# Rotary products ahead of the sums of squares, with the two tiles' squares taken in turn (Trainium2, one core)

## The chip, the core and the metric

The kernel runs on one core of a Trainium2 chip. Times are microseconds (us) on the device for the whole program. TensorE is PE in the rows, VectorE is DVE, ScalarE is ACT, GpSimd is POOL, SyncE is SP.

## What is computed

The input x has 8 sequences of 256 tokens with 128 features. Layer 0 is a spiking unit with a mixture of experts and layer 1 starts with an LSTM; that front takes the first quarter of the time and the change does not touch it. Behind it stands a transformer of 6 layers, cut here to its attention with 16 heads of 64:

```python
def attn_layer(x, Wqkv, qs, ksc, Wo):
    qkv = x @ Wqkv
    q, k, v = jnp.split(qkv, 3, -1)
    ...
    q = l2norm(q) * qs
    k = l2norm(k) * ksc
    q = q * cos * scale + rotate_half(q) * sin * scale
    k = k * cos * inv + rotate_half(k) * sin * inv
    out = local_attention(q, k, v)      # windows of 32, each sees itself and the one before
    return out.transpose(0, 2, 1, 3).reshape(b, n, INNER) @ Wo
```

Each attention is followed by a feed-forward layer with a layer norm and a Gelu. The scales qs and ksc are folded into the tables of cos and sin, so a query is rotated first and divided by its length after. The length needs the sum of squares over the 64 numbers of a head.

## The kernel before

The transformer works in 48 sequences n (6 layers of 8). One sequence is 4 units, g = 0 to 3, of 4 heads each. A unit handles 256 tokens as two tiles of 128 (j = 0, 1). Each engine runs a written-out program `unit(n, g)` for one unit after the other: 3 sequences unrolled, a rolled loop from n = 3 to 47, and 3 more unrolled to drain. Work on one unit is spread over the unit steps of the engines: projection and rotation in step u, scores and softmax in step u + 1, values and output projection in step u + 3. The feed-forward layer of an earlier sequence is spread in pieces over the same steps. All order between engines is by semaphores, and each engine runs its own instructions strictly in the order written.

The path of one unit in the rows of the profile:

- PE projects x into the PSUM banks p_qk[0] and p_qk[1] (`project`, L785), then the values into p_v (L796).
- ACT squares each bank into `sq` (L978, `copies_in`) and copies p_v out (L982). Then in the same step it copies oT (L1021), and the turned queries and keys qT, kT (L998, L1000), on which PE's scores wait. Later come the logarithm and exponential of the sums (L987, L991, `inverse_norms`), the exponential of the softmax (L1007), in steps g = 1 and 2 copies of the feed-forward layer (L1033), and in g = 3 the Gelu with two table loads (L1068, L1069).
- DVE's `rotate` takes per tile a sum of squares (L1132), the product with cos (L1139) and the two halves of the product with sin (L1144, L1145). After the second sum the sums are clamped (L1142), which frees ACT for the logarithm. In step g = 1 four operations of the layer norm's inverse deviation (L1190, L1193, L1196, L1201) are set between these. In g = 3 the next sequence is copied in (L1108, L1109). Then come `norms` (L1151, L1153, L1155), `softmax` (L1161, L1165), the residual sums (L1181, L1215, L1207), and `sums` (L1172, L1174).
- POOL adds the cos and sin products of each tile (L1256), multiplies by the inverse length (L1262), and divides the softmax (L1285). At the head of step g = 0 it has two operations of the feed-forward layer (L1272, L1278).

The bank p_qk[j] may be written again only when its last reader is done. Before, that was the rotation, through the semaphore rot_ok.

Of the kernel before, what the change touches and what calls it, by code (L numbers as in the profile page):

```python
# [8 lines left out]
ALU = mybir.AluOpType  # L9
ACT = mybir.ActivationFunctionType  # L10
AX = mybir.AxisListType
# [8 lines left out]
LAYERS, HEADS, HD, WIN = 6, 16, 64, 32  # L20
# [4 lines left out]
TILES = T // 128  # L25
# [530 lines left out]
def transformer(nc, io, x, x1):  # L556
# [4 lines left out]
    with ctx:  # L561
        def sb(name, shape, dt=F32):
            return ctx.enter_context(nc.sbuf_tensor(name, shape, dt))

        def sem(name):
            return ctx.enter_context(nc.semaphore(name))
# [21 lines left out]
        sq = sb("t_sq", [128, TILES, QK])  # L588
        ss = sb("t_ss", [128, TILES, 2 * GH])
# [32 lines left out]
        def bank(name):  # L622
            return ctx.enter_context(nc.psum_tensor(name, [128, 512], F32))

        p_qk = [bank("p_qk0"), bank("p_qk1")]
# [7 lines left out]
        xs_ok, qk_mm, v_mm, sq_ok, v_ok = sem("xs_ok"), sem("qk_mm"), sem("v_mm"), sem("sq_ok"), sem("v_ok")  # L633
        vp_ok = [sem(f"vp_ok{g}") for g in range(GROUPS)]
        rot_ok, ss_ok, ln_ok, er_ok, n_ch, rn_ok = (
            sem("rot_ok"), sem("ss_ok"), sem("ln_ok"), sem("er_ok"), sem("n_ch"), sem("rn_ok"))
# [15 lines left out]
        def whole(n):  # L652
            return isinstance(n, int)

        def live(n):

            return not whole(n) or 0 <= n < NS

        def has(n, g, back):

            return not whole(n) or 0 <= 4 * n + g - back < 4 * NS

        def loads(n, back):

            return (n - back) // B + 1 if whole(n) else (n + (B - back)) >> 3

        def layer(n):
            if whole(n):
                return n // B
            return nc.s_assert_within(n >> 3, 0, LAYERS - 1, skip_runtime_bounds_check_because="n is below LAYERS * B")  # L670
# [28 lines left out]
        def _(sp):  # L699
# [24 lines left out]
            for s in (in_wo, in_ln, in_w1, in_w2):  # L724
                load({name: 0 for _, _, name in small}, s)
# [46 lines left out]
        def _(pe):  # L772
# [3 lines left out]
            def project(n, g):  # L776
                if g == 0:
                    pe.wait_ge(xs_ok, n + 1)
                    pe.wait_ge(in_w, 16 * loads(n, 0))
                base = g * GC if whole(n) else ((n >> 3) & 1) * (GROUPS * GC) + g * GC  # L780
                before = has(n, g, 1)
                for j in range(TILES):
                    if before:
                        pe.wait_ge(rot_ok, (4 * n + g) * TILES + j - TILES + 1)
                    pe.matmul(p_qk[j][:], xs[:, j * 128:(j + 1) * 128], wqkv[:, bass.ds(base, QK)],  # L785
                              start=True, stop=True).then_inc(qk_mm, 1)
                if has(n, g, 3):
                    values_ready(n, g)
                if before:
                    pe.wait_ge(v_ok, 4 * n + g)  # L790
                    if g == 2 and live(n - 2):
                        pe.wait_ge(up_ok, FCH * (n - 2) + 1)
                    if g == 1 and live(n - 3):
                        pe.wait_ge(ffn_ok, n - 2)
                for j in range(TILES):
                    last = pe.matmul(p_v[:, j * VC:(j + 1) * VC], xs[:, j * 128:(j + 1) * 128],  # L796
                                     wqkv[:, bass.ds(base + QK, VC)], start=True, stop=True)
                last.then_inc(v_mm, 1)
# [38 lines left out]
            def values_ready(n, g):  # L837
                u = 4 * n + g - 3
                pe.wait_ge(vp_ok[(g + 1) % GROUPS], 32 * n + 32 if g == 3 else 32 * n)
                if has(n, g, 4):  # L840
                    pe.wait_ge(oT_ok, u)
                pe.wait_ge(pT_ok, u + 1)
                pe.wait_ge(sub_ok, min(u + 2, 4 * NS) if whole(n) else u + 2)
# [124 lines left out]
        def _(act):  # L968
# [2 lines left out]

            def copies_in(n, g):
                u = 4 * n + g
                for j in range(TILES):
                    act.wait_ge(qk_mm, u * TILES + j + 1)
                    if has(n, g, 1):
                        act.wait_ge(ss_ok, u)
                    act.activation(sq[:, j, :], p_qk[j][:], ACT.Square).then_inc(sq_ok, 1)  # L978
                act.wait_ge(v_mm, u + 1)
                if live(n - 1):  # L980
                    act.wait_ge(pv_mm, u - 3)
                act.activation(vn[:, g, :, :].rearrange("p j c -> p (j c)"), p_v[:], ACT.Copy).then_inc(v_ok, 1)  # L982

            def inverse_norms(n, g):
                u = 4 * n + g
                act.wait_ge(ss_ok, u + 1)
                act.activation(lns[:], ss[:], ACT.Ln, scale=RS * RS).then_inc(ln_ok, 1)  # L987
                act.wait_ge(ln_ok, u + 1)
                if has(n, g, 1):
                    act.wait_ge(rn_ok, u)  # L990
                act.activation(ers[:], lns[:], ACT.Exp, scale=-0.5).then_inc(er_ok, 1)  # L991
# [103 lines left out]
        def _(dve):  # L1095
# [18 lines left out]
            def rotate(n, g):  # L1114
                u = 4 * n + g
                lay = layer(n) * (TILES * 256)
                if has(n, g, 1):
                    dve.wait_ge(qkn_ok, u * TILES)
                for j in range(TILES):
                    dve.wait_ge(sq_ok, u * TILES + j + 1)  # L1120
                    if j == 0 and has(n, g, 1):
                        dve.wait_ge(er_ok, u)
                    q = p_qk[j][:].rearrange("p (k h d) -> p k h d", k=2, h=GH)
                    c = cosp[:, j, :].rearrange("p (k h d) -> p k h d", k=2, h=GH)
                    s = sinp[:, j, :].rearrange("p (k h d) -> p k h d", k=2, h=GH)

                    def table(which, d0, d1):
                        t = tab[:, bass.ds(lay + j * 256 + which * 128, 128)].rearrange("p (k d) -> p k d", k=2)
                        return t[:, :, d0:d1].unsqueeze(2).broadcast_to([128, 2, GH, d1 - d0])

                    def squares():
                        return dve.tensor_reduce(ss[:, j, :], sq[:, j, :].rearrange("p (h d) -> p h d", d=HD), AX.X, ALU.add)  # L1132

                    last = j == TILES - 1
                    ins = squares()
                    if last:
                        ins.then_inc(n_ch, 1)
                    inverse_deviation(n, g, 2 * j)
                    dve.tensor_tensor(c, q, table(0, 0, HD), ALU.mult)  # L1139
                    if last:  # L1140
                        dve.wait_ge(n_ch, 3 * u + 1)
                        dve.tensor_scalar(ss[:], ss[:], 1e-24, None, ALU.max).then_inc(ss_ok, 1)  # L1142
                    inverse_deviation(n, g, 2 * j + 1)
                    dve.tensor_tensor(s[:, :, :, 0:32], q[:, :, :, 32:64], table(1, 0, 32), ALU.mult)  # L1144
                    dve.tensor_tensor(s[:, :, :, 32:64], q[:, :, :, 0:32], table(1, 32, 64), ALU.mult).then_inc(rot_ok, 1)  # L1145

            def norms(n, g):

# [34 lines left out]
            def inverse_deviation(n, g, k):  # L1183


                if g == 1 and live(n - 2):
                    m = n - 2
                    if k == 0:
                        dve.wait_ge(erv_ok, m + 1)
                        dve.tensor_tensor(nv[:], erv[:], erv[:], ALU.mult).then_inc(nv_ch, 1)  # L1190
                    if k == 1:
                        dve.wait_ge(nv_ch, 3 * m + 1)
                        dve.scalar_tensor_tensor(nv[:], nv[:], -0.5, var[:], ALU.mult, ALU.mult).then_inc(nv_ch, 1)  # L1193
                    if k == 2:
                        dve.wait_ge(nv_ch, 3 * m + 2)
                        dve.scalar_tensor_tensor(nv[:], nv[:], 1.5, erv[:], ALU.add, ALU.mult).then_inc(nv_ch, 1)  # L1196
                    if k == 3:
                        dve.wait_ge(nv_ch, 3 * m + 3)
                        if live(n - 3):
                            dve.wait_ge(xn_ok, m)  # L1200
                        dve.tensor_tensor(xh[:], xc[:], nv[:], ALU.mult).then_inc(xh_ok, 1)  # L1201
# [189 lines left out]
```

## Time and profile before

| | before |
|---|---|
| median of 3 runs | 2691.63 us (2691.36 to 2694.03) |
| the profiled execution, its own time | 2692.66 us |
| its span | 2690.8 us |
| busy share of the span: PE, DVE, ACT, POOL | 84%, 77%, 54%, 47% |
| granted TensorE clock in the loop | 0.98 of full speed |
| one sequence, 1507.35 to 1548.73 us: PE, DVE, ACT, POOL busy | 35.61, 34.90, 26.40, 24.84 of 41.38 us |

Busy shares are averages over the whole program. The transformer begins at 657.0 us with the first copy of L1108. In the rolled loop every sequence looks like every other one, so one sequence is read closely and multiplied. A bracket behind a row of the timeline is the idle time of the engine ahead of it and who ended it.

### The profile page before, as it was taken

What the parts mean: (1) busy time and instruction counts of PE and PEld (TensorE: products, weight loads), DVE (VectorE), ACT (ScalarE), POOL (GpSimd) and SP (SyncE); (2) the same over time, 40 slices, a digit from 0 to 9 for tenths busy, and PEclk for the clock granted to TensorE, in tenths of its full rate; (3) what the DMA queues carried; (4) which work ended last, traced back from release to release, by engine and by line L of the source; (5) the groups of instructions that cost most, each with busy time, mean ns of one, the idle gap of its engine ahead of it and who ended that gap; (6) DMA issues with size and microseconds to landing.
All of it is one profiled execution on the core that took longest, in us unless ns stands there. A gap on an engine that the chain in (4) does not pass through costs nothing.

```text
span 2690.8 us, 101304 instructions
## 1 busy us (share of the span) xinstructions
PE 2264.6 (84%) x38761; PEld 1665.3 (62%) x38761; DVE 2084.2 (77%) x6272; ACT 1441.8 (54%) x3309; POOL 1277.7 (47%) x1346
## 2 busy tenths in 40 slices
PE   5888888873888888888988888888888898888885
PEld 3766767762665666666656666666666666666663
DVE  4666666654988888888888888888888888888883
ACT  1222222221566666666666666666666666666664
POOL 3000000002655655656556556565565655655652
PEclk9555555555999999999999999999999999999997
DMA  1000000002100011000110001100011000110000
GB/s 65 3 3 3 3 3 3 2 2 86 30 26 21 22 31 51 23 22 23 54 29 20 24 20 55 28 24 24 20 52 32 20 24 20 32 30 22 20 24 20
DMA packets 44965, 68.48 MB, mean 25 GB/s; under 512 B 14804, under 2 KB 22668, under 8 KB 43664
## 3 DMA queue, kind: packets, MB, share of 16 engines
q1 hardware_dynamic: 43648, 65.42, 7.9%
q8 instruction: 95, 1.56, 0.2%
q10 hardware_dynamic: 1168, 1.06, 0.1%
q14 instruction: 54, 0.44, 0.1%
HBM read 21.37 MB, written 1.05 MB: 8 GB/s over the span
## 4 chain that ended last, share of the span: by engine, by line
DVE 41%; issue 18%; ACT 11%; PE 2%; ACTq 1%; DVEq 1%; POOL 1%; SPq 0%; DMA 0%; POOLq 0%
DVE t_nt L1153 5%; DVE t_ss L1132 5%; DVE t_ssub L1165 5%; DVE t_smax L1161 5%; DVE t_cosp L1139 4%; ACT t_sq L978 4%; DVE t_sinp L1145 4%; DVE t_sinp L1144 4%; DVE t_nt L1151 2%; DVE t_xs L1109 2%; ACT L1069 2%; DVE t_ss L1142 2%; ACT t_fa L1033 1%; ACT t_fg L1033 1%; DVE t_nv L1190 1%
## 5 line engine op out<-in xcount | busy, mean ns | idle before, releaser
L1256 POOL TENSOR_TENSOR t_cosp<-t_cosp,t_sinp 128x512 f32<-128x512 f32 x384 | 487.3, 1269 | 514.4 <-DVE t_sinp L1145 514.4
L1262 POOL TENSOR_TENSOR t_qkn<-t_cosp,t_rn 128x512 f32<-128x512 f32 x384 | 392.4, 1043 | 96.6 <-DVE t_rn L1155 96.6
L1132 DVE TENSOR_REDUCE t_ss<-t_sq 128x8 f32<-128x512 f32 x384 | 261.2, 680 | 217.0 <-ACT t_sq L978 208.8
L785 PE MATMUL p_qk<-t_wqkv,t_xs 128*128 (+1 forms) x768 | 372.4, 608 | 49.2 <-DVE t_xs L1109 29.4
L1007 ACT ACTIVATE t_prob<-t_ssub 128x512 f32<-128x512 f32 x192 | 121.0, 630 | 447.4 <-DVE t_ssub L1165 447.4
L538 POOL TENSOR_TENSOR hs<-h,halves 128x8 f32 (+1 forms) x256 | 53.8, 210 | 547.2 <-DVE h L434 547.2
L288 PEld LDWEIGHTS p_gates<-hp,whp 128*128 128x128 bf16 x6144 | 197.3, 105 | 161.5 <-DVE hp L432 121.9
L288 PE MATMUL p_gates<-hp,whp 128*128 128x8 bf16 x6144 | 211.4, 169 | 94.3 <-DVE hp L432 82.1
L1285 POOL TENSOR_TENSOR t_prob<-t_prob,t_pinv 128x512 f32<-128x512 f32 x192 | 200.4, 1044 | 182.3 <-DVE t_pinv L1174 182.3
L1139 DVE TENSOR_TENSOR t_cosp<-p_qk,t_tab 128x512 f32<-128x512 f32 x384 | 261.0, 680 | 0.0
L785 PEld LDWEIGHTS p_qk<-t_wqkv,t_xs 128*128 128x128 f32 x768 | 144.8, 194 | 172.6 <-issue 157.8
L796 PEld LDWEIGHTS p_v<-t_wqkv,t_xs 128*128 128x128 f32 x768 | 143.0, 191 | 141.1 <-issue 116.3
L796 PE MATMUL p_v<-t_wqkv,t_xs 128*128 (+1 forms) x768 | 202.8, 387 | 23.6 <-DVE hs L1215 20.4
L893 PE MATMUL p_b<-t_oT,t_wo 128*128 128x256 f32 x768 | 220.3, 411 | 0.8 <-issue 0.8
L978 ACT ACTIVATE t_sq<-p_qk 128x512 f32<-128x512 f32 x384 | 208.2, 595 | 21.2 <-PE p_qk L785 20.6
L331 ACT ACTIVATE th<-p_gates 128x32 f32<-128x32 f32 x256 | 50.6, 198 | 297.4 <-PE p_gates L288 297.4
L857 PEld LDWEIGHTS p_so<-t_pT,t_vp 64*64 64x64 f32 x6144 | 163.1, 134 | 66.1 <-issue 66.1
L857 PE MATMUL p_so<-t_pT,t_vp 64*64 64x32 f32 x6144 | 195.7, 222 | 2.3 <-DVE t_ssub L1165 2.2
L879 PE MATMUL p_so<-t_kT,t_qT 64*32 64x64 f32 x12288 | 196.8, 224 | 0.0
L857 PE MATMUL p_so<-t_pT,t_vn 64*64 64x32 f32 x6144 | 191.9, 219 | 0.0
L879 PEld LDWEIGHTS p_so<-t_kT,t_qT 64*32 64x32 f32 x12288 | 164.9, 108 | 42.4 <-issue 42.4
L857 PEld LDWEIGHTS p_so<-t_pT,t_vn 64*64 64x64 f32 x6144 | 164.3, 135 | 0.0
(174 smaller groups left out, 5210.0 us busy)
## 6 DMA issues: line engine op xcount, KB each, us to landing
t_vp<-t_vn SPq DMA_DIRECT2D x192, 192.0 KB, 2.4
t_wqkv<-in_wqkv SPq DMA_DIRECT2D x6, 1536.0 KB, 7.7
t_vp<-t_vn SPq DMA_DIRECT2D x192, 32.0 KB, 2.0
t_wo<-in_wo SPq DMA_DIRECT2D x6, 512.0 KB, 3.7
t_w<-in_w SPq DMA_DIRECT2D x6, 342.0 KB, 3.3
w<-in_e_w SPq DMA_DIRECT2D x2, 1024.0 KB
t_w<-in_w SPq DMA_DIRECT2D x6, 171.0 KB
xT<-in_xT SPq DMA_DIRECT2D x4, 256.0 KB, 6.4
```

The source lines that it names most:

```text
L288: last = pe.matmul(p_gates[j // SG][:, col:col + B], whp[:, w, g * 128:(g + 1) * 128], hp[:, k, :], start=False, stop=(k == 2), skip_group ...
L785: pe.matmul(p_qk[j][:], xs[:, j * 128:(j + 1) * 128], wqkv[:, bass.ds(base, QK)], start=True, stop=True).then_inc(qk_mm, 1)
L796: last = pe.matmul(p_v[:, j * VC:(j + 1) * VC], xs[:, j * 128:(j + 1) * 128], wqkv[:, bass.ds(base + QK, VC)], start=True, stop=True)
L857: last = pe.matmul(p_o[64 * par:64 * par + 64, r, at:at + WIN], v[rows, s, j, h * HD:(h + 1) * HD], pT[rows, (g + 1) % 2, 2 * par + hp, (2 ...
L879: last = pe.matmul(p_s[q * WIN:(q + 1) * WIN, par, col:col + 2 * WIN], qT[rows, hp, t:t + WIN], kT[rows, hp, t:t + 2 * WIN], start=False, ...
L893: last = pe.matmul(p_b[:, 0:T], wo[:, (2 * (g - 3) + hp) % 8, :], oT[:, hp, :], start=(hp == 0), stop=(hp == 1))
L978: act.activation(sq[:, j, :], p_qk[j][:], ACT.Square).then_inc(sq_ok, 1)
L1132: return dve.tensor_reduce(ss[:, j, :], sq[:, j, :].rearrange("p (h d) -> p h d", d=HD), AX.X, ALU.add)
L1139: dve.tensor_tensor(c, q, table(0, 0, HD), ALU.mult)
L1256: pool.tensor_tensor(cosp[:, j, :], cosp[:, j, :], sinp[:, j, :], ALU.add).then_inc(add_ok, 1)
L1262: pool.tensor_tensor(qkn[:, j, :].rearrange("p (h d) -> p h d", d=HD), cosp[:, j, :].rearrange("p (h d) -> p h d", d=HD), rn[:, j, :].unsq ...
L1285: pool.tensor_tensor(p, p, pinv[:].unsqueeze(2).broadcast_to([128, 2 * GH, 2 * WIN]), ALU.mult).then_inc(prob_ok, 1)
```

## The change

In `rotate` DVE no longer begins a tile with its sum of squares. It takes the three products of tile 0 as soon as PE has projected it, then the three of tile 1, then the sum of tile 1, that of tile 0, and the clamp. ACT squares tile 1 first, copies p_v, and squares tile 0 after DVE has rotated it. So one bank is never read by ACT and DVE at once: DVE reads tile 1 only after ACT's square of it, and ACT reads tile 0 only after DVE's products. PE waits for the square of tile 0 and for the rotation of tile 1 before it writes the banks again. The operations of the inverse deviation keep to their tiles, at other places between the products.

```diff
@@ -780,8 +780,10 @@
                 base = g * GC if whole(n) else ((n >> 3) & 1) * (GROUPS * GC) + g * GC
                 before = has(n, g, 1)
                 for j in range(TILES):
-                    if before:
-                        pe.wait_ge(rot_ok, (4 * n + g) * TILES + j - TILES + 1)
+                    if before and j == 0:
+                        pe.wait_ge(sq_ok, (4 * n + g) * TILES)
+                    if before and j == 1:
+                        pe.wait_ge(rot_ok, (4 * n + g) * TILES)
                     pe.matmul(p_qk[j][:], xs[:, j * 128:(j + 1) * 128], wqkv[:, bass.ds(base, QK)],
                               start=True, stop=True).then_inc(qk_mm, 1)
                 if has(n, g, 3):
@@ -971,15 +973,16 @@
 
             def copies_in(n, g):
                 u = 4 * n + g
-                for j in range(TILES):
-                    act.wait_ge(qk_mm, u * TILES + j + 1)
-                    if has(n, g, 1):
-                        act.wait_ge(ss_ok, u)
-                    act.activation(sq[:, j, :], p_qk[j][:], ACT.Square).then_inc(sq_ok, 1)
+                act.wait_ge(qk_mm, u * TILES + 2)
+                if has(n, g, 1):
+                    act.wait_ge(ss_ok, u)
+                act.activation(sq[:, 1, :], p_qk[1][:], ACT.Square).then_inc(sq_ok, 1)
                 act.wait_ge(v_mm, u + 1)
                 if live(n - 1):
                     act.wait_ge(pv_mm, u - 3)
                 act.activation(vn[:, g, :, :].rearrange("p j c -> p (j c)"), p_v[:], ACT.Copy).then_inc(v_ok, 1)
+                act.wait_ge(rot_ok, u * TILES + 1)
+                act.activation(sq[:, 0, :], p_qk[0][:], ACT.Square).then_inc(sq_ok, 1)
 
             def inverse_norms(n, g):
                 u = 4 * n + g
@@ -1117,9 +1120,10 @@
                 if has(n, g, 1):
                     dve.wait_ge(qkn_ok, u * TILES)
                 for j in range(TILES):
-                    dve.wait_ge(sq_ok, u * TILES + j + 1)
-                    if j == 0 and has(n, g, 1):
-                        dve.wait_ge(er_ok, u)
+                    if j == 0:
+                        dve.wait_ge(qk_mm, u * TILES + 1)
+                    else:
+                        dve.wait_ge(sq_ok, u * TILES + 1)
                     q = p_qk[j][:].rearrange("p (k h d) -> p k h d", k=2, h=GH)
                     c = cosp[:, j, :].rearrange("p (k h d) -> p k h d", k=2, h=GH)
                     s = sinp[:, j, :].rearrange("p (k h d) -> p k h d", k=2, h=GH)
@@ -1128,21 +1132,18 @@
                         t = tab[:, bass.ds(lay + j * 256 + which * 128, 128)].rearrange("p (k d) -> p k d", k=2)
                         return t[:, :, d0:d1].unsqueeze(2).broadcast_to([128, 2, GH, d1 - d0])
 
-                    def squares():
-                        return dve.tensor_reduce(ss[:, j, :], sq[:, j, :].rearrange("p (h d) -> p h d", d=HD), AX.X, ALU.add)
-
-                    last = j == TILES - 1
-                    ins = squares()
-                    if last:
-                        ins.then_inc(n_ch, 1)
+                    dve.tensor_tensor(c, q, table(0, 0, HD), ALU.mult)
                     inverse_deviation(n, g, 2 * j)
-                    dve.tensor_tensor(c, q, table(0, 0, HD), ALU.mult)
-                    if last:
-                        dve.wait_ge(n_ch, 3 * u + 1)
-                        dve.tensor_scalar(ss[:], ss[:], 1e-24, None, ALU.max).then_inc(ss_ok, 1)
-                    inverse_deviation(n, g, 2 * j + 1)
                     dve.tensor_tensor(s[:, :, :, 0:32], q[:, :, :, 32:64], table(1, 0, 32), ALU.mult)
                     dve.tensor_tensor(s[:, :, :, 32:64], q[:, :, :, 0:32], table(1, 32, 64), ALU.mult).then_inc(rot_ok, 1)
+                    inverse_deviation(n, g, 2 * j + 1)
+                if has(n, g, 1):
+                    dve.wait_ge(er_ok, u)
+                dve.tensor_reduce(ss[:, 1, :], sq[:, 1, :].rearrange("p (h d) -> p h d", d=HD), AX.X, ALU.add)
+                dve.wait_ge(sq_ok, u * TILES + 2)
+                dve.tensor_reduce(ss[:, 0, :], sq[:, 0, :].rearrange("p (h d) -> p h d", d=HD), AX.X, ALU.add).then_inc(n_ch, 1)
+                dve.wait_ge(n_ch, 3 * u + 1)
+                dve.tensor_scalar(ss[:], ss[:], 1e-24, None, ALU.max).then_inc(ss_ok, 1)
 
             def norms(n, g):
```

Line numbers behind the edit shift: in the changed kernel the cos product is L1135, the sin products L1137 and L1138, the sums L1142 (tile 1) and L1144 (tile 0), the clamp L1146, the squares L979 (tile 1) and L985 (tile 0).

DVE, in the rolled loop, the rotation of step g = 2, before (p_qk0 and p_qk1 are the banks of the two tiles):

```order
L1132 TENSOR_REDUCE t_ss<-t_sq 128x8
L1139 TENSOR_TENSOR t_cosp<-p_qk0,t_tab 128x512
L1144 TENSOR_TENSOR t_sinp<-p_qk0,t_tab 128x8x32
L1145 TENSOR_TENSOR t_sinp<-p_qk0,t_tab 128x8x32
L1120 REGISTER_ALU
L1132 TENSOR_REDUCE t_ss<-t_sq 128x8
L1139 TENSOR_TENSOR t_cosp<-p_qk1,t_tab 128x512
L1141 ISA
L1142 TENSOR_SCALAR t_ss<-t_ss 128x16
L1144 TENSOR_TENSOR t_sinp<-p_qk1,t_tab 128x8x32
L1145 TENSOR_TENSOR t_sinp<-p_qk1,t_tab 128x8x32
```

and in the changed kernel:

```order
L1135 TENSOR_TENSOR t_cosp<-p_qk0,t_tab 128x512
L1137 TENSOR_TENSOR t_sinp<-p_qk0,t_tab 128x8x32
L1138 TENSOR_TENSOR t_sinp<-p_qk0,t_tab 128x8x32
L1135 TENSOR_TENSOR t_cosp<-p_qk1,t_tab 128x512
L1137 TENSOR_TENSOR t_sinp<-p_qk1,t_tab 128x8x32
L1138 TENSOR_TENSOR t_sinp<-p_qk1,t_tab 128x8x32
L1142 TENSOR_REDUCE t_ss<-t_sq 128x8
L1143 REGISTER_ALU
L1144 TENSOR_REDUCE t_ss<-t_sq 128x8
L1145 ISA
L1146 TENSOR_SCALAR t_ss<-t_ss 128x16
```

The six products now stand together and the two sums and the clamp behind them; the three small operations of `norms` follow in both.

ACT, in the same loop, step g = 2, from the squares to the exponential of the sums, before:

```order
L975 ISA
L978 ACTIVATE t_sq<-p_qk0 128x512
L975 REGISTER_ALU
L978 ACTIVATE t_sq<-p_qk1 128x512
L979 REGISTER_ALU
L982 ACTIVATE t_vn<-p_v 128x512
L1021 ACTIVATE t_oT<-p_so 128x2x4x64
L998 ACTIVATE t_qT<-p_a 128x512
L1000 ACTIVATE t_kT<-p_b 128x2x256
L987 ACTIVATE t_lns<-t_ss 128x16
L991 ACTIVATE t_ers<-t_lns 128x16
```

and in the changed kernel:

```order
L976 ISA
L979 ACTIVATE t_sq<-p_qk1 128x512
L980 REGISTER_ALU
L983 ACTIVATE t_vn<-p_v 128x512
L984 REGISTER_ALU
L985 ACTIVATE t_sq<-p_qk0 128x512
L1024 ACTIVATE t_oT<-p_so 128x2x4x64
L1001 ACTIVATE t_qT<-p_a 128x512
L1003 ACTIVATE t_kT<-p_b 128x2x256
L990 ACTIVATE t_lns<-t_ss 128x16
L994 ACTIVATE t_ers<-t_lns 128x16
```

One square has moved behind the copy of p_v, and oT, qT and kT stand behind it.

## Rows read from the trace of the kernel before

**Rows 1.** One line of the kernel: all copies of L1108 in the rolled loop.

```profile
L1108 DVE COPY t_xs<-hs x45: 271/273/276, 806.9 to 2630.3; 64x256 f32 x45
```

**Rows 2.** Waits of DVE in the rolled loop: us in total, times, longest.

```profile
DVE t_ss L1132 <- ACT t_sq L978: 202.7, 176, 3.1
```

**Rows 3.** Timeline of DVE over one sequence: start, length, engine, line, idle before.

```profile
1507.35 0.69 DVE L1132 TENSOR_REDUCE t_ss<-t_sq 128x8 f32<-128x512 f32 x1 [0.29 <-ACT t_sq L978]
...
1512.86 0.18 DVE L1151 SCALAR_TENSOR_TENSOR t_nt<-t_ers 128x16 f32<-128x16 f32 x1
...
1513.37 0.68 DVE L1161 TENSOR_REDUCE t_smax<-p_so 128x8 f32<-128x512 f32 x1
...
1519.54 0.69 DVE L1132 TENSOR_REDUCE t_ss<-t_sq 128x8 f32<-128x512 f32 x1 [3.14 <-ACT t_sq L978]
...
1525.02 0.68 DVE L1161 TENSOR_REDUCE t_smax<-p_so 128x8 f32<-128x512 f32 x1
...
1528.96 0.69 DVE L1132 TENSOR_REDUCE t_ss<-t_sq 128x8 f32<-128x512 f32 x1 [0.82 <-ACT t_sq L978]
...
1532.09 1.12 DVE L1196 SCALAR_TENSOR_TENSOR t_nv<-t_nv,t_erv 128x256 f32<-128x256 f32 x1
...
1536.60 0.68 DVE L1161 TENSOR_REDUCE t_smax<-p_so 128x8 f32<-128x512 f32 x1
...
1539.92 0.69 DVE L1132 TENSOR_REDUCE t_ss<-t_sq 128x8 f32<-128x512 f32 x1 [0.29 <-ACT t_sq L978]
1540.52 0.68 DVE L1139 TENSOR_TENSOR t_cosp<-p_qk,t_tab 128x512 f32<-128x512 f32 x1
...
1541.78 0.67 DVE L1132 TENSOR_REDUCE t_ss<-t_sq 128x8 f32<-128x512 f32 x1
...
1543.49 0.41 DVE L1145 TENSOR_TENSOR t_sinp<-p_qk,t_tab 128x256 f32<-128x256 f32 x1
...
1544.02 1.26 DVE L1153 SCALAR_TENSOR_TENSOR t_nt<-t_nt,t_ss 128x16 f32<-128x16 f32 x1
...
1545.40 0.68 DVE L1161 TENSOR_REDUCE t_smax<-p_so 128x8 f32<-128x512 f32 x1
...
1548.22 0.20 DVE L1174 RECIPROCAL t_pinv<-t_psm 128x8 f32<-128x8 f32 x1
```

**Rows 4.** Timeline of POOL in the same sequence.

```profile
1518.05 1.81 POOL L1278 TENSOR_TENSOR t_fh<-t_fa,t_fg 114x768 f32<-114x768 f32 x1
...
1539.71 1.05 POOL L1285 TENSOR_TENSOR t_prob<-t_prob,t_pinv 128x512 f32<-128x512 f32 x1 [0.91 <-DVE t_pinv L1174]
...
1543.98 1.26 POOL L1256 TENSOR_TENSOR t_cosp<-t_cosp,t_sinp 128x512 f32<-128x512 f32 x1 [0.77 <-DVE t_sinp L1145]
```

**Rows 5.** Timeline of ACT in the same sequence.

```profile
1510.15 0.41 ACT L1052 ACTIVATE t_xf<-hs 64x255 f32 x1
...
1514.81 0.63 ACT L1007 ACTIVATE t_prob<-t_ssub 128x512 f32<-128x512 f32 x1 [3.16 <-DVE t_ssub L1165]
...
1518.91 1.09 ACT L978 ACTIVATE t_sq<-p_qk 128x512 f32<-128x512 f32 x2
...
1541.97 0.59 ACT L1000 ACTIVATE t_kT<-p_b 128x512 f32<-128x512 f32 x1
1543.28 0.22 ACT L987 ACTIVATE t_lns<-t_ss 128x16 f32<-128x16 f32 x1 [0.72 <-DVE t_ss L1142]
1543.53 0.22 ACT L991 ACTIVATE t_ers<-t_lns 128x16 f32<-128x16 f32 x1
```

**Rows 6.** Timeline of PE in the same sequence.

```profile
1535.23 1.11 PE L909 MATMUL p_v<-t_xn,t_w 128*114 128x256 f32 x4 [1.40 <-ACT t_xn L1042]
...
1537.04 1.88 PE L785 MATMUL p_qk<-t_wqkv,t_xs 128*128 x4
...
1542.97 0.99 PE L879 MATMUL p_so<-t_kT,t_qT 64*32 64x64 f32 x64
...
1545.72 0.59 PE L785 MATMUL p_qk<-t_wqkv,t_xs 128*128 x1
```

## The prediction, made before the changed kernel ran

> **What bounds the kernel now.** I began with the page's span and shares (the table above), where no engine is full, and went on to the regularity of the transformer: the copies of line 1108 come once per sequence, 45 in the rolled loop, at 806.9 to 2630.3 us, so one sequence of four units takes 1823.4/44 = 41.4 us and the loop is two thirds of the span [rows 1]. The list of waits shows one large wait of DVE in that loop: 202.7 us in 176 waits of the sum of squares (L1132) for ACT's square (L978), 1.15 us per unit [rows 2]. DVE's timeline of one sequence then gives a ledger [rows 3]. I call W the wait ahead of a unit's first instruction, A the stretch from there to the softmax maximum (L1161), B the stretch from the maximum to the end of the reciprocal (L1174). For g = 3, 0, 1, 2:
>
> - W = 0.29, 3.14, 0.82, 0.29, sum 4.54 (the brackets).
> - A = 1513.37 - 1507.35 = 6.02; 1525.02 - 1519.54 = 5.48; 1536.60 - 1528.96 = 7.64; 1545.40 - 1539.92 = 5.48; sum 24.62.
> - B = 3.03, 3.12, 3.03, 3.02 (next start less its wait, less the maximum), sum 12.20.
>
> Together 41.36 us. DVE carries the loop, but PE is hardly looser: in unit g = 2 the projection starts at 1537.04 and the next one at 1545.72, 8.68 us for a unit that takes DVE 8.81 [rows 6]. So the change is priced on DVE and then checked against PE's round.
>
> **The change, part by part.** No arithmetic is removed: the same instructions in another order.
>
> *The wait W.* The first products of a unit now need only the projection of tile 0, which is ready early: unit g = 3's projection starts at 1545.72 and DVE turned to that unit at 1548.42 at the earliest, 2.7 us later; a tile's two passes take about 1 us. W falls to about 0.05 in every unit. What was late is next needed at tile 1: its square must be there 1.26 us later (from L1139 at 1540.52 to 1541.78, three products [rows 3]). For g = 1, 2, 3 the waits were 0.82 at most, so this is covered. For g = 0 it is not; see below.
>
> *The port stall.* L1153 touches 16 numbers per partition and takes 1.26 us: it starts just after POOL's addition of tile 1 (1543.98, 1.26 us) and ends with it [rows 3, 4]. In g = 1 the stall falls on L1196 instead (1.12 us), in g = 3 on one of the copies that feed the next sequence. In the new order the two sums of squares lie beside that addition. A sum is not held: L1132 at 1519.54 took its usual 0.69 us while POOL ran L1278 from 1518.05 to 1519.86 [rows 3, 4]. The Trainium skill, "SBUF — State Buffer", section "Who interferes with whom", says the same, that tensor_reduce never contends on trn2.
>
> *What is newly exposed.* The clamp of the sums (L1142 before) now comes last, so ACT's logarithm and exponential (1543.28 to 1543.75, 0.47 us [rows 5]), hidden before behind the last two products, stand in the open. Unit g = 2, counted from its first product: tile 0's last product ends at 1.26 + 0.08 = 1.34, tile 1's at 2.60; POOL's second addition starts 0.09 later (1543.90 to 1543.98) and ends at 3.96; the sums end at 3.80; I take the clamp as held by the addition, as L1153 was, so it ends at 4.00. ACT's pair with hand-overs 0.55, then the three small operations unheld, 0.51 (1512.86 to 1513.37 [rows 3]): A = 5.06. If the clamp were not held, 4.98.
>
> *ACT's queue.* The second square now waits for tile 0's last product, with the copies of oT, qT and kT behind it, and PE's scores behind those. Square from 1.38, then three copies at half a microsecond each: kT ends at 3.45. The scores end 1.40 after kT (1542.56 to 1543.96 [rows 5, 6]), at 4.85, before the 5.06 of DVE. But PE sets kT too: 5.52 us after its projection started (1537.04 to 1542.56), and at 8.68 per unit it will sometimes be the later.
>
> *Unit g = 1* holds four more operations of 0.33 us. L1190 will lie beside POOL's division (1.05 us [rows 4]) and be held to 1.35, so tile 0 ends at 2.01; L1196 is held by the first addition to 3.65, tile 1 ends at 4.31, the sums at 5.84, the clamp at 5.92: A = 6.95. kT ends at about 4.1; from kT to the next projection is 3.16 in g = 2 (1542.56 to 1545.72) and here one more product group of 0.95 us (1535.23 on, 1.11 with its tail [rows 6]), so g = 2's projection starts at 8.21 after g = 1's first product. DVE needs 6.95 + 3.03 + 0.05 = 10.03 for the unit, so PE leads by 1.82.
>
> *Unit g = 2:* kT at the later of 3.45 and 5.52 - 1.82 = 3.70; scores 5.10; A = 5.13. Unit length 8.20.
>
> *Unit g = 3:* its projection began at -1.82 + 8.68 = 6.86 of the unit before, a lead of 1.34 only. kT at 4.18. Behind kT stand ACT's two copies into xf (0.41 each, less the overlap: 0.72 [rows 5]) and then the pair, 0.55, and 0.51: A = 5.96, not the 5.14 of DVE's own chain.
>
> *Unit g = 0:* ACT still has the exponential, two table loads and the Gelu ahead of the square: 1513.37 to 1518.91 is 5.54 after g = 3's maximum, and 0.63 for the square [rows 3, 5]. Tile 1's products start at 6.17 and end at 7.51. POOL is as late: its product L1278 began 1.66 after the reciprocal's end and takes 1.81, so it is free at 3.02 + 3.47 = 6.49; two additions end at 9.01. Clamp 9.04, ACT's pair 9.59, maximum 10.10. Less B of g = 3 and the 0.05, A = 7.02. So of the 3.14 us that g = 0 waits now, half stays as a wait ahead of tile 1.
>
> *Sum.* A: 5.96 + 7.02 + 6.95 + 5.13 = 25.06 (24.62 now). W: 0.2 (4.54). B: 12.20. 37.46 us per sequence against 41.36: 3.9 less, 45 times, 176 us. The three unrolled sequences have less to win, about 0.4 us per unit (5.48 to 5.06) and some waits in the third: 8 us as an estimate. The front and the last stretch, which rotates nothing, stay. 2692.66 (the profiled execution) - 184 = 2508.7; the median of the runs shown is 1.0 lower, so 2507.6.
>
> **Rivals.**
>
> *Larger gain.* If PE's round and the xf copies don't hold g = 3 and g = 2, DVE's own chains stand (A 5.14, 7.02, 6.95, 5.06): 36.6 per sequence, another 38 us, 2470. For it: among DVE's waits none for the scores stands high. Against: 8.68 per unit on PE. Chance 0.1.
>
> *Collisions of POOL and DVE.* L1193 and L1201 will be issued just ahead of POOL's additions in g = 1. If POOL waits for them, each addition starts 0.24 later, about 0.5 us per sequence, 22 us, 2530. L1153 shows only DVE held, never POOL. The page "SBUF — State Buffer" of the Trainium skill has a rule in the same section by which this would happen: "Issue order, not op shape, decides who blocks." No row here shows POOL held. Chance 0.1.
>
> *Half the gain is lost on ACT and PE.* If ACT's second square and what is behind it cost half a microsecond more in each unit (a late wake after the new wait, oT late for PE), scores end after DVE's chain in all four units: 2 us per sequence, 90 us, 2598. For it: the way from kT to the scores' end is 1.40 already and DVE's own 5.06 leaves it 0.2. Against: ACT idles long behind its copies, 3.16 us in g = 3 [rows 5], and takes up any work there. Chance 0.18.
>
> *Slower.* If POOL's addition holds the sums as it holds L1153, both sums start only when it ends (3.97) and the maximum comes at 6.4, 1.3 later in g = 2, 1.2 in g = 0, 1.0 in g = 1, 0.6 in g = 3: 4.1 us per sequence, 2692. It decides from 3.9 us per sequence on. Against it stands L1132 beside L1278. Chance 0.05, 0.03 of it beyond the bound.
>
> *Nothing changes* would need PE to be the only bound; but PE stood idle for 1.40 us ahead of L909 in g = 1 alone [rows 6]. Chance 0.02.
>
> **How the numbers follow.** The forecast has 0.55; its own range, from the clamp and the held operations, is 2490 to 2530. With the larger gain's edge and half of the third rival the range is 2482 to 2585. A difference under 0.2% (5 us) can't be told from none in this kernel. Faster: 0.95; same 0.02; slower 0.03.
>
> **What would show it.** DVE's wait for ACT's square falls from 202.7 to about 80 us in the loop, all of it at tile 1 of g = 0. The three small operations take under 0.2 us each. A new wait of L1151's counterpart for ACT's exponential of about 0.5 us in each unit. The distance of two copies of line 1108 is 37.4. The prediction is wrong if DVE waits for the scores at L1161 in most units, if POOL's additions grow beyond 1.27, or if the sums take more than 0.7 us.

## The result and the profile after

The changed kernel takes 2501.45 us (median of 4 runs, 2500.47 to 2505.53) against 2691.49 us beside it. The ratio is 0.9295, 95% interval 0.9279 to 0.9311: 7% faster. The profiled execution took 2505.53 us, its span is 2503.7 us. From the page of the changed kernel, the span, the busy shares, and the shares of the chain of work that ended last:

```profile
span 2503.7 us, 100933 instructions
...
PE 2210.1 (88%) x38761; PEld 1662.1 (66%) x38761; DVE 1925.7 (77%) x6272; ACT 1474.2 (59%) x3309; POOL 1285.1 (51%) x1346
...
PE 32%; DVE 17%; ACT 12%; issue 11%; DVEq 1%; POOL 1%; ACTq 1%; SPq 0%; DMA 0%; POOLq 0%
```

DVE's busy time fell from 2084.2 to 1925.7 us although it does the same work: an instruction that is held by POOL counts as busy for as long as it is held, and most of that time is gone. The chain that ended last went mostly over DVE before; now PE has more of it than DVE. The same line of the page of the kernel before:

```profile
DVE 41%; issue 18%; ACT 11%; PE 2%; ACTq 1%; DVEq 1%; POOL 1%; SPq 0%; DMA 0%; POOLq 0%
```

The copies into the next sequence (L1111 now, as [rows 1]):

```profile
L1111 DVE COPY t_xs<-hs x45: 284/285/288, 799.0 to 2442.2; 64x256 f32 x45
```

44 sequences take 1643.2 us, 37.35 each, against 1823.4 and 41.44. That is 180.2 us of the 187.1 between the two spans. The stretch from the first copy of all to the first in the loop fell by 10.9 us (149.9 to 139.0). It holds the three unrolled sequences, which gave 7.3 us of it (113.6 to 106.3 us, up to the reciprocal ahead of the loop), and most of the loop's first sequence, which gave 3.6. The front and the tail came out 3.0 and 1.0 us longer in this execution.

DVE's waits in the loop, which answer to [rows 2] (us in total, times, longest):

```profile
DVE t_nt L1152 <- ACT t_ers L994: 92.4, 176, 0.5
DVE t_cosp L1135 <- ACT t_sq L979: 59.4, 44, 1.4
...
DVE t_cosp L1135 <- issue: 24.0, 44, 0.6
```

The wait of 202.7 us for ACT's square has become 59.4 us (about 80 were predicted), all of it at tile 1 of g = 0. A wait of 24.0 us at the head of the rolled loop is new. The wait for the exponential of the sums has grown to 92.4 us, 0.51 to 0.53 in each unit; before, only g = 1 had it:

```profile
DVE t_nt L1151 <- ACT t_ers L991: 20.6, 44, 0.5
```

DVE's timeline over one sequence, as [rows 3]:

```profile
1401.73 0.69 DVE L1135 TENSOR_TENSOR t_cosp<-p_qk,t_tab 128x512 f32<-128x512 f32 x1 [0.54 <-issue]
...
1404.44 0.69 DVE L1135 TENSOR_TENSOR t_cosp<-p_qk,t_tab 128x512 f32<-128x512 f32 x1 [1.36 <-ACT t_sq L979]
...
1408.23 0.68 DVE L1162 TENSOR_REDUCE t_smax<-p_so 128x8 f32<-128x512 f32 x1
...
1411.34 0.69 DVE L1135 TENSOR_TENSOR t_cosp<-p_qk,t_tab 128x512 f32<-128x512 f32 x1
1411.95 0.80 DVE L1191 TENSOR_TENSOR t_nv<-t_erv 128x256 f32<-128x256 f32 x1
...
1413.34 0.41 DVE L1194 SCALAR_TENSOR_TENSOR t_nv<-t_nv,t_var 128x256 f32<-128x256 f32 x1
...
1418.60 0.68 DVE L1162 TENSOR_REDUCE t_smax<-p_so 128x8 f32<-128x512 f32 x1
...
1421.63 0.69 DVE L1135 TENSOR_TENSOR t_cosp<-p_qk,t_tab 128x512 f32<-128x512 f32 x1
...
1425.46 0.17 DVE L1146 TENSOR_SCALAR t_ss<-t_ss 128x16 f32<-128x16 f32 x1
1426.17 0.17 DVE L1152 SCALAR_TENSOR_TENSOR t_nt<-t_ers 128x16 f32<-128x16 f32 x1 [0.53 <-ACT t_ers L994]
1426.38 0.17 DVE L1154 SCALAR_TENSOR_TENSOR t_nt<-t_nt,t_ss 128x16 f32<-128x16 f32 x1
...
1426.68 0.68 DVE L1162 TENSOR_REDUCE t_smax<-p_so 128x8 f32<-128x512 f32 x1
...
1429.70 0.69 DVE L1135 TENSOR_TENSOR t_cosp<-p_qk,t_tab 128x512 f32<-128x512 f32 x1
...
1435.51 0.68 DVE L1162 TENSOR_REDUCE t_smax<-p_so 128x8 f32<-128x512 f32 x1
...
1439.08 0.69 DVE L1135 TENSOR_TENSOR t_cosp<-p_qk,t_tab 128x512 f32<-128x512 f32 x1 [0.54 <-issue]
```

Read as the ledger of the prediction (g = 3, 0, 1, 2; the reciprocals end 3.02 to 3.11 us behind the maxima as before):

| | before | predicted | measured |
|---|---|---|---|
| W | 0.29, 3.14, 0.82, 0.29 | 0.05 each | 0.00, 0.54, 0.00, 0.00 |
| A | 6.02, 5.48, 7.64, 5.48 | 5.96, 7.02, 6.95, 5.13 | 5.81, 6.50, 7.26, 5.05 |
| sum of W and A | 29.16 | 25.26 | 25.16 |
| sequence | 41.38 | 37.46 | 37.35 |

The sum of A is the same 24.62 us as before. So in the ledger the whole gain stands in the wait W, but not because the order behind it is neutral. Inside A two changes cancel. DVE now waits 3.2 us more there: 1.36 for the square of tile 1 in g = 0, 2.10 for the exponential in the four units where it was 0.47, and 0.2 ahead of the copies of L1111. And it is busy 3.3 us less, 31.63 us per sequence where it was 34.90:

```profile
1401.73:1439.08 37.35, 34.88 (x639) 25.85 (x638) 31.63 (x76) 27.17 (x56) 25.02 (x23) 1.00 0.08 25
```

(The columns are the length, then PE, PEld, DVE, ACT and POOL busy, the granted clock of TensorE, DMA's share and GB/s.) The experiments take the two parts of the change apart.

### The profile page after: what moved, and what is told of

Same layout as the page of the kernel before. It is cut to its first block, busy times and chain, and to the rows that moved or that the text cites. A ratio compares the mean times of both kernels' runs of the same rounds, so it can differ in the third digit from the quotient of the medians.

```text
span 2503.7 us, 100933 instructions
## 1 busy us (share of the span) xinstructions
PE 2210.1 (88%) x38761; PEld 1662.1 (66%) x38761; DVE 1925.7 (77%) x6272; ACT 1474.2 (59%) x3309; POOL 1285.1 (51%) x1346
## 4 chain that ended last, share of the span: by engine, by line
PE 32%; DVE 17%; ACT 12%; issue 11%; DVEq 1%; POOL 1%; ACTq 1%; SPq 0%; DMA 0%; POOLq 0%
PE p_qk L787 6%; PE p_b L895 4%; PE p_so L859 4%; PE p_so L881 4%; PE p_a L911 3%; PE p_v L798 3%; DVE t_smax L1162 3%; PE p_a L822 2%; ACT t_qT L1001 2%; DVE t_sinp L1138 2%; PE p_v L911 2%; DVE t_ssub L1166 2%; ACT L1071 2%; DVE t_nv L1191 2%; PE p_so L873 1%
## 5 line engine op out<-in xcount | busy, mean ns | idle before, releaser
L1257 POOL TENSOR_TENSOR t_cosp<-t_cosp,t_sinp 128x512 f32<-128x512 f32 x384 | 497.2, 1303 | 126.3 <-DVE t_sinp L1138 126.2
L787 PE MATMUL p_qk<-t_wqkv,t_xs 128*128 (+1 forms) x768 | 365.8, 599 | 19.9 <-DMA t_wqkv<-in_wqkv 17.5
L1135 DVE TENSOR_TENSOR t_cosp<-p_qk,t_tab 128x512 f32<-128x512 f32 x384 | 263.4, 686 | 93.6 <-ACT t_sq L979 61.1
L895 PE MATMUL p_b<-t_oT,t_wo 128*128 128x256 f32 x768 | 212.0, 398 | 0.8 <-issue 0.8
L798 PE MATMUL p_v<-t_wqkv,t_xs 128*128 (+1 forms) x768 | 197.4, 379 | 0.4 <-DVE t_ssub L1166 0.4
L881 PE MATMUL p_so<-t_kT,t_qT 64*32 64x64 f32 x12288 | 191.2, 219 | 0.0
L881 PEld LDWEIGHTS p_so<-t_kT,t_qT 64*32 64x32 f32 x12288 | 160.2, 106 | 40.5 <-issue 40.5
L1173 DVE TENSOR_REDUCE t_psm<-t_prob 128x8 f32<-128x512 f32 x192 | 131.7, 686 | 37.3 <-ACT t_prob L1010 37.2
L1137 DVE TENSOR_TENSOR t_sinp<-p_qk,t_tab 128x256 f32<-128x256 f32 x384 | 158.7, 413 | 0.0
```

What stands on the lines that cost most here:

```text
L881: last = pe.matmul(p_s[q * WIN:(q + 1) * WIN, par, col:col + 2 * WIN], qT[rows, hp, t:t + WIN], kT[rows, hp, t:t + 2 * WIN], start=False, ...
L895: last = pe.matmul(p_b[:, 0:T], wo[:, (2 * (g - 3) + hp) % 8, :], oT[:, hp, :], start=(hp == 0), stop=(hp == 1))
L1173: dve.tensor_reduce(psm[:], prob[:, (g + 1) % 2], AX.X, ALU.add).then_inc(inv_ch, 1)
L1257: pool.tensor_tensor(cosp[:, j, :], cosp[:, j, :], sinp[:, j, :], ALU.add).then_inc(add_ok, 1)
```

## The experiments

All ratios are to the kernel before, run beside them; that kernel read 2694.94 us beside e1 to e4, 2695.99 us beside e5 to e8 and 2693.96 us beside e9 and e10, so ratios are compared and not medians. Line numbers in the diffs' rows differ by a few lines from kernel to kernel.

**e1, the order without the early start.** DVE begins a tile only after its square, and ACT squares tile 0, tile 1, and then copies p_v. DVE's part of the edit, against the changed kernel:

```diff
-                    if j == 0:
-                        dve.wait_ge(qk_mm, u * TILES + 1)
-                    else:
-                        dve.wait_ge(sq_ok, u * TILES + 1)
+                    dve.wait_ge(sq_ok, u * TILES + j + 1)
```

> Only the new order of DVE: the products of both tiles first, then the sums and the clamp; but ACT squares tile 0, then tile 1, then copies p_v, and DVE begins each tile only after its square, as before the change. My theory (the gain is the early start of tile 0 plus the end of the port stall, less the exposed logarithm and exponential, and both parts are needed): the waits ahead of a unit come back (3.15, 0.84, 0.35, 0.35 us), the small operations stay unheld, one sequence takes about 39.0 us and the kernel about 2577 us. Rival 1 (the early start is the whole gain): about 2690. Rival 2 (the order is the whole gain, the wait is only shifted): about 2501.

Measured: 2586.16 us, ratio 0.9596 (0.9580 to 0.9612). The first products of the four units in DVE's timeline of e1:

```profile
1406.93 0.69 DVE L1129 TENSOR_TENSOR t_cosp<-p_qk,t_tab 128x512 f32<-128x512 f32 x1 [0.82 <-ACT t_sq L978]
...
1417.12 0.69 DVE L1129 TENSOR_TENSOR t_cosp<-p_qk,t_tab 128x512 f32<-128x512 f32 x1 [0.29 <-ACT t_sq L978]
...
1425.48 0.69 DVE L1129 TENSOR_TENSOR t_cosp<-p_qk,t_tab 128x512 f32<-128x512 f32 x1 [0.29 <-ACT t_sq L978]
...
1437.15 0.69 DVE L1129 TENSOR_TENSOR t_cosp<-p_qk,t_tab 128x512 f32<-128x512 f32 x1 [3.31 <-ACT t_sq L978]
```

The four waits are back (0.82, 0.29, 0.29 and 3.31 for g = 1, 2, 3, 0), and still a sequence takes 39.21 us and not 41.4, since A is now 22.30 us in sum. The order alone is worth 4.0%. Both rivals fall. Against e1 the changed kernel has 4.2 us less of W and 2.3 us more of A: more than half of what the early start takes out of W comes back further on.

**e2, the early start without the order.** Tile 0 straight from the bank, but the sums and the clamp between the products of tile 1:

```diff
+                    if j == 1:
+                        dve.tensor_reduce(ss[:, 1, :], sq[:, 1, :] ..., AX.X, ALU.add)
                     dve.tensor_tensor(c, q, table(0, 0, HD), ALU.mult)
...
+                    if j == 1:
+                        dve.tensor_reduce(ss[:, 0, :], sq[:, 0, :] ..., AX.X, ALU.add)
+                        dve.tensor_scalar(ss[:], ss[:], 1e-24, None, ALU.max)
                     dve.tensor_tensor(s[:, :, :, 0:32], q[:, :, :, 32:64], table(1, 0, 32), ALU.mult)
```

> Only the early start: tile 0 is rotated straight from its bank, ACT's order is that of the changed kernel, but DVE takes the sum of tile 1 ahead of its products, the sum of tile 0 after the cosine product of tile 1, then the clamp, then the two sine products, so that the logarithm and exponential are hidden again. My theory: L1154's counterpart is held by POOL's second addition again (1.26 us), the stretch to the maximum is 5.48 instead of 5.05 in g = 2 and about 0.4 longer in g = 0 and 1, 0.2 in g = 3; about 1.2 us per sequence more than the changed kernel, 2555 us. Rival 1 (early start is the whole gain): 2501. Rival (hiding the logarithm and exponential is worth more than the stall costs): 2480 or less.

Measured: 2563.99 us, ratio 0.9515 (0.9500 to 0.9531), 2.4% above the changed kernel by the ratios. DVE in step g = 2 of e2, the small operations and the maximum:

```profile
1411.32 0.17 DVE L1154 SCALAR_TENSOR_TENSOR t_nt<-t_ers 128x16 f32<-128x16 f32 x1
1411.53 1.14 DVE L1156 SCALAR_TENSOR_TENSOR t_nt<-t_nt,t_ss 128x16 f32<-128x16 f32 x1
...
1412.79 0.68 DVE L1164 TENSOR_REDUCE t_smax<-p_so 128x8 f32<-128x512 f32 x1
```

The first small operation slips in ahead of POOL's addition, the second is held for 1.14 us, and in this step no wait for the exponential is seen. So hiding ACT's 0.5 us brings back a stall of 1 us. The stretch W and A together is 0.47, 0.24 and 0.40 us longer than in the changed kernel in g = 2, 3 and 0. Unit g = 1 is another case, only 0.12 us longer: there DVE waits 1.14 us for the exponential (L1154), and its small operations are not held. Early start alone is worth 4.9%, the order alone 4.0%, both together 7.05%: both are needed, and they overlap.

**e3, kT earlier in step g = 1.**

```diff
+                if g != 1:
+                    second_square(u)
...
                 if has(n, g, 1):
                     turned(n, g)
+                if has(n, g, 0) and g == 1:
+                    second_square(4 * n + g)
```

> The changed kernel, but in step g = 1 ACT copies oT, qT and kT ahead of the square of tile 0. My theory: the loop that sets the period now runs from DVE's first products in g = 1 over ACT's copies to PE, through PE's rounds of g = 2 and g = 3, and over ACT's pair in g = 3 back to DVE. kT in g = 1 comes 0.5 us earlier, every sequence is 0.5 shorter, 2479 us. Rival (DVE sets the period with its own work, PE only follows): no change, 2501.

Measured: 2504.99 us, ratio 0.9295 (0.9280 to 0.9311), the same as the changed kernel. My theory of the loop fell here, and the rival's number stands. ACT in steps g = 1 and g = 2 of e3 (copies of kT, and in g = 2 the square of tile 0):

```profile
1413.68 0.59 ACT L1007 ACTIVATE t_kT<-p_b 128x512 f32<-128x512 f32 x1
...
1422.29 0.60 ACT L989 ACTIVATE t_sq<-p_qk 128x512 f32<-128x512 f32 x1 [0.61 <-DVE t_sinp L1144]
...
1423.74 0.62 ACT L1007 ACTIVATE t_kT<-p_b 128x512 f32<-128x512 f32 x1
```

kT of g = 1 did come earlier (it ends 3.65 us after the step's first product, 4.17 in the changed kernel), and so did the projection of g = 2. But in g = 2 the square of tile 0 now waits 0.61 us for DVE's rotation, and kT ends 3.46 us after the step's first product, as in the changed kernel (3.45). PE's lead ends in another wait. Counted from the first product of g = 1, the copy of kT in g = 2 ends after 13.74 us in both kernels.

**e4, both tiles early in g = 0.**

```diff
-                    if j == 0:
-                        dve.wait_ge(qk_mm, u * TILES + 1)
+                    if j == 0 or g == 0:
+                        dve.wait_ge(qk_mm, u * TILES + j + 1)
```

and in that step ACT squares tile 0 ahead of the copy of p_v and tile 1 behind it.

> The changed kernel, but in step g = 0 DVE rotates tile 1 too straight from its bank, and ACT squares tile 0 first and tile 1 after the copy of p_v. This takes away the wait of 1.35 us ahead of tile 1 in g = 0. My theory: that wait is worth next to nothing, since the same stretch is set by ACT's chain behind the Gelu, by PE's scores, which end at 1408.14 when the maximum starts at 1408.23, and by POOL, whose additions end at 1407.14 behind its feed-forward product: at most 0.1 us per sequence, 2497 to 2501 us. Rival (the wait is a loss as it stands): 1.35 us per sequence less, 2440 us.

Measured: 2504.92 us, ratio 0.9293 (0.9277 to 0.9308), the same. DVE in g = 0 of e4 from tile 1's first product over the clamp to the maximum, and POOL's additions beside it:

```profile
1404.57 0.68 DVE L1138 TENSOR_TENSOR t_cosp<-p_qk,t_tab 128x512 f32<-128x512 f32 x1
...
1407.50 1.12 DVE L1151 TENSOR_SCALAR t_ss<-t_ss 128x16 f32<-128x16 f32 x1
...
1409.66 0.69 DVE L1167 TENSOR_REDUCE t_smax<-p_so 128x8 f32<-128x512 f32 x1
```

```profile
1406.09 2.50 POOL L1262 TENSOR_TENSOR t_cosp<-t_cosp,t_sinp 128x512 f32<-128x512 f32 x2
```

The wait of 1.35 us ahead of tile 1 is gone, and the clamp, now earlier, takes 1.12 us instead of 0.17: it is held until POOL's two additions end at 1408.59. The maximum comes at the same place, 10.03 us after that of g = 3 (10.06 in the changed kernel). The lead was handed to POOL, but POOL is not its only taker: PE's scores of this step (L881), which follow ACT's copies behind the Gelu, end at 1409.61, 0.05 us ahead of the maximum. They would have kept it there without the held clamp too; no run tells the two apart.

**e5, the pair ahead of the xf copies in g = 3.**

```diff
-                feed_forward(n, g)
+                if g < 3:
+                    feed_forward(n, g)
                 normalised(n, g)
                 if has(n, g, 0):
                     inverse_norms(n, g)
+                if g == 3:
+                    feed_forward(n, g)
```

> The changed kernel, but in step g = 3 ACT takes the logarithm and exponential of the sums ahead of its two copies into xf. The copies of e3 had no worth, so my theory of the loop is mended: the period runs over DVE in g = 1, DVE's rotation in g = 2, kT, PE to the projection of g = 3, kT there, the xf copies, the pair, and the maximum of g = 3. This run takes the xf copies out of it. The maximum of g = 3 then waits for PE's scores or for DVE's own chain, about 0.35 us earlier: 37.0 us per sequence, about 16 us less than the changed kernel, ratio to the kernel before 0.923 to 0.925. Rival (PE's round alone sets the period): ratio 0.9295, no change.

Measured: 2501.33 us, ratio 0.9285 (0.9273 to 0.9298): it can't be told from the changed kernel. DVE in e5, the first product and the maximum of g = 3, the residual sum behind it, and the clamp of the next g = 0:

```profile
1428.40 0.69 DVE L1138 TENSOR_TENSOR t_cosp<-p_qk,t_tab 128x512 f32<-128x512 f32 x1
...
1433.89 0.69 DVE L1165 TENSOR_REDUCE t_smax<-p_so 128x8 f32<-128x512 f32 x1
...
1435.67 0.42 DVE L1185 TENSOR_TENSOR hs<-hs,p_b 128x256 f32 x1 [0.36 <-PE p_b L895]
...
1442.75 0.46 DVE L1149 TENSOR_SCALAR t_ss<-t_ss 128x16 f32<-128x16 f32 x1
```

The step that I named did shrink: the maximum comes 5.49 us after the first product and not 5.81. But the residual sum then waits 0.36 us for PE's output projection, and what ACT wins toward g = 0 ends in a clamp held for 0.46 us by POOL. A sequence takes 37.33 us.

**e6, e3 and e5 together.**

> e5 with the order of e3 in step g = 1 (copies of oT, qT and kT ahead of the square of tile 0). By the mended theory kT of g = 2 is held by DVE's rotation and not by g = 1's kT, so this adds nothing to e5: the same ratio within 0.1%. Rival (e3 showed nothing only because the xf copies hid it): 0.5 us per sequence more than e5, ratio 0.915.

Measured: 2501.31 us, ratio 0.9279 (0.9266 to 0.9291). It adds nothing to e5 that can be told, as expected. Since e5 itself gave nothing, this says little about the mended theory.

**e7, the small operations behind the maximum in g = 1.**

```diff
+                if g == 1 and has(n, g, 0):
+                    norms(n, g)
...
-                if has(n, g, 0):
+                if has(n, g, 0) and g != 1:
                     norms(n, g)
```

> The changed kernel, but in step g = 1 DVE takes the maximum of the scores while ACT takes the logarithm and exponential, and the three small operations behind it. DVE's wait of 0.53 us in g = 1 is covered and DVE gets to step g = 2 some 0.25 to 0.45 us earlier. My theory: kT of g = 2 has two holders that end together (PE's round from its projection, and the square behind DVE's rotation), so moving one alone gives nothing: ratio 0.9295 as the changed kernel. Rival (exposed ACT time on DVE is worth what it takes): 0.45 us per sequence, 20 us, ratio 0.922.

Measured: 2501.01 us, ratio 0.9280 (0.9267 to 0.9292): no gain that can be told, though DVE no longer waits for the exponential in g = 1. ACT's copy of kT in step g = 2 of e7:

```profile
1420.07 0.59 ACT L1003 ACTIVATE t_kT<-p_b 128x512 f32<-128x512 f32 x1
```

The step's first product stands at 1416.86, so kT ends 3.80 us behind it and not 3.45; the projection stands at 1415.13, 5.53 us ahead of kT's end, which is PE's own round (5.52 before). From the first product of g = 1 the copy of kT ends after 13.73 us, as in the changed kernel. DVE's lead ends at PE.

**e8, e3, e5 and e7 together.**

> e3, e5 and e7 together: PE and DVE both reach step g = 2 earlier, and the xf copies are out of the way. My theory: the two holders of kT in g = 2 both move by about 0.45 us, and 0.35 us is won in g = 3: 36.55 us per sequence, 36 us less than the changed kernel, ratio 0.916. Rival (no more than e5 alone): 0.924.

Measured: 2477.72 us, ratio 0.9189 (0.9177 to 0.9202), faster than both kernels: 1.1% below the changed one. All copies of its loop (L1120):

```profile
L1120 DVE COPY t_xs<-hs x45: 284/285/288, 796.3 to 2416.9; 64x256 f32 x45
```

1620.6/44 = 36.83 us per sequence, 0.5 less than in e5 to e7. None of e3, e5, e6 and e7 moved the ratio by more than 0.002; the three edits together move it by 0.0106. I had expected 0.0135, and e5's share is what is missing.

**e9, e3 and e7 together, without e5.**

> e3 and e7 together, without e5: PE and DVE both reach step g = 2 about 0.45 us earlier, the xf copies stay ahead of the pair. If the two holders of kT in g = 2 are what e8 freed, this does as well as e8 or nearly: ratio 0.918 to 0.920. If the xf copies had to go too, it stays at 0.926 to 0.928.

Measured: 2476.12 us, ratio 0.9193 (0.9180 to 0.9205), the same as e8. All copies of its loop (L1117):

```profile
L1117 DVE COPY t_xs<-hs x45: 284/285/288, 794.0 to 2415.0; 64x256 f32 x45
```

36.84 us per sequence. The first product of g = 2 and the copy of kT behind it:

```profile
1407.97 0.69 DVE L1141 TENSOR_TENSOR t_cosp<-p_qk,t_tab 128x512 f32<-128x512 f32 x1
...
1410.81 0.62 ACT L1007 ACTIVATE t_kT<-p_b 128x512 f32<-128x512 f32 x1
```

The first product of g = 1 stands at 1398.19, so the copy of kT in g = 2 ends 13.24 us behind it, where the changed kernel, e3 and e7 have 13.73 or 13.74. These 0.5 us are the gain of a sequence. So the gain of e8 is that of e3 and e7 as a pair: kT of g = 2 has two holders, PE's round and the square behind DVE's rotation, and it comes earlier only when both do.

**e10, the changed kernel again.**

> The changed kernel itself once more, on the same chip and in the same rounds as e9, to have its ratio beside the small differences of e3 to e9. Expected 0.9295 within 0.1%.

Measured: 2502.15 us, ratio 0.9294 (0.9282 to 0.9307).

## Why the prediction was right, point by point

*The wait W* fell about as priced, from 4.54 to 0.54 us per sequence where 0.2 was given. The remainder is one I did not name: 0.54 us at the head of the rolled loop, with nothing that the profile shows to wait for. That it lay inside the wait of 3.14 us before is inferred. It costs nothing here, since tile 1 waits for its square anyway (1404.44).

*The port stall* is gone where it was, though g = 1 keeps two held operations (L1191 and L1197, below): the small operations take 0.17 us each (1426.17, 1426.38), and the sums keep their 0.68 us beside POOL's additions. The rival by which POOL holds the sums is ruled out by every unit. e2 shows the stall coming back with the old order. The clamp at 1425.46 ends at 1425.63, after POOL's pair of additions (1423.06 + 2.53 = 1425.59); it took its usual 0.17 us, so this row doesn't show a hold. That it can be held was an assumption, and e4 shows it, 1.12 us.

*The exposed pair* costs 0.51 to 0.53 us of wait per unit, as priced (0.55). It was not new in each unit, as I had written: g = 1 had 0.47 us of it before, ahead of L1151, so the change added it in three units.

*POOL held by DVE*, the rival with a tenth, happened on a smaller scale. POOL's additions in the changed kernel (start, length):

```profile
1413.49 1.39 POOL L1257 TENSOR_TENSOR t_cosp<-t_cosp,t_sinp 128x512 f32<-128x512 f32 x1 [1.02 <-DVE t_sinp L1138]
...
1423.06 2.53 POOL L1257 TENSOR_TENSOR t_cosp<-t_cosp,t_sinp 128x512 f32<-128x512 f32 x2 [0.30 <-DVE t_sinp L1138]
```

In g = 1 the addition takes 1.39 us and not 1.27 (the second row is two of them), since L1194 was issued at 1413.34, ahead of it. 0.12 us and not the 0.24 I had given, twice per sequence. Additions beyond 1.27 were one of my three signs of being wrong, and this one came; the other two did not (no wait for the scores at L1162, no sum above 0.68). As a sign it was drawn too sharply: the two additions lost 0.24 us together. The rule of the Trainium skill, "SBUF — State Buffer", section "Who interferes with whom", that issue order decides who blocks, agrees with this row: DVE's operation ended 0.26 us after the addition's recorded start, though the addition grew by only half of that.

*Unit g = 1* was under-sized: 7.26 and not 6.95 (the terms written there, 5.92 + 0.55 + 0.51, already add to 6.98). L1191 was held beside POOL's division as said (0.80 us), L1197's hold ended 0.12 us later with the addition, and hand-overs of 0.05 to 0.1 us that I left out make the rest. *Unit g = 0* was over-sized in A, 6.50 against 7.02, since A is counted from 0.54 later; from maximum to maximum it is 10.06 us (1435.51 to 1445.57) where 10.10 was predicted. *Unit g = 2* 5.05, predicted 5.13: kT ended 3.45 us after the first product, by DVE's rotation as much as by PE's round. PE's lead over DVE was 2.09 us and not 1.82, since g = 1 took DVE longer than I had it.

*Unit g = 3*, where I said that PE's lead would be short and the xf copies would stand ahead of the pair, came out 5.81 against 5.96. ACT from the copy of kT to the pair in the changed kernel:

```profile
1433.17 0.59 ACT L1003 ACTIVATE t_kT<-p_b 128x512 f32<-128x512 f32 x1
...
1434.07 0.41 ACT L1055 ACTIVATE t_xf<-hs 64x255 f32 x1
1434.50 0.22 ACT L990 ACTIVATE t_lns<-t_ss 128x16 f32<-128x16 f32 x1
1434.75 0.22 ACT L994 ACTIVATE t_ers<-t_lns 128x16 f32<-128x16 f32 x1
```

No gap stands between them. PE's round of 8.7 us that carries it there is the same as before (its projections of g = 2 and g = 3):

```profile
1419.54 1.88 PE L787 MATMUL p_qk<-t_wqkv,t_xs 128*128 x4
...
1428.25 1.88 PE L787 MATMUL p_qk<-t_wqkv,t_xs 128*128 x4
```

*What sets the period* I had right as a place but not as a single chain. I had both terms of kT in g = 2 in the working, 3.45 by the rotation and 3.70 by PE, and took the larger as the only one; measured they are level at 3.45. So e3, which moves PE alone, and e7, which moves DVE alone, give nothing that can be told, and e9, which moves both, gives 1.1%. In g = 3 the pair behind the xf copies is level within 0.3 us with PE's output projection, and in g = 0 the square behind the Gelu with POOL's additions (e5, e4) and, in e4, with PE's scores. That these last two are level is read from rows of e5 and e4; no run moved both sides of either.

*The other rivals.* Half the gain lost on ACT and PE (0.18) did not come: DVE waits for no score in the loop, and A is 24.62 us where 25.06 was given. Nor did the larger gain (0.1), which needed A = 5.14 in g = 3: it is 5.81 with the xf copies ahead of the pair, and e5, without them there, has PE's output projection in their place.

*The sum.* 3.9 us per sequence were predicted and 4.1 came (44 intervals), 8 us in the three unrolled sequences and 7.3 came. Part of the closeness is luck: W and A together came out 0.26 us over in g = 1 and 0.20, 0.03 and 0.13 under in g = 3, 0 and 2, which leaves 0.1. No term that carries the gain had the wrong sign.

## What to carry to other kernels

Find the engine that waits, price its wait unit by unit, and then write down what the freed engine meets next: of the 3.14 us of g = 0, 1.36 us stood again ahead of the next tile. Where DVE has small operations on two SBUF inputs, or a clamp, put sums or products from PSUM beside POOL's work and the small ones behind it, even if an ACT latency comes into the open: here 0.5 us of it cost less than the 1 us held. In a loop whose chains are nearly level, a shortening may be worth nothing alone and something beside another; look for the second holder of the same buffer before you drop it.

## What was not expected of the hardware

A rolled loop's head costs DVE 0.54 us once per iteration when no wait hides it (24.0 us in 44 iterations), more than a whole small operation. At the entry into the loop it was 0.26 us (766.52), and in the unrolled units the first product follows the reciprocal with no idle time between. And an instruction of DVE that is held by POOL looks busy in the profile: DVE's busy time fell by 158.5 us with the same 6272 instructions. That goes for a clamp of 128x16 numbers too (1.12 us in e4).
